# Taking every idle matmul out of a four-layer transformer kernel

**Profile.** How to read it: one execution, slowest core, us unless ns; L and a number is a source line. 1 busy time by engine, 2 the same in 40 slices (tenths; PEclk the granted TensorE clock), 3 DMA queues, 4 the chain that set the end, 5 groups by cost and what they waited for, 6 DMA issues and landing times. The chain is left out here.

```text
span 212.0 us, 6156 instructions; the slowest of 8 cores (209.0 to 212.0 us)
## 1 busy us (share of the span) xinstructions
PE 187.9 (89%) x2325; PEld 125.2 (59%) x2325; DVE 146.2 (69%) x466; ACT 142.0 (67%) x285; POOL 46.3 (22%) x97
## 2 busy tenths in 40 slices
PE   7767998999999999999989999998987768897764
PEld 5657733755666667567658576665756645444543
DVE  3779588699979967437889889974454558932231
ACT  5777766677877857784574876869974463896231
POOL 6247005709200101200133140240341200000120
PEclk9999999699999999999999999999999999999999
DMA  3799931000000000000000000000000000000000
GB/s 83 55 329 275 309 94 45 2 3 1 4 4 3 1 4 6 1 3 0 0 3 5 1 4 3 5 4 0 4 3 0 0 0 3 3 3 0 0 3 12
DMA packets 7227, 6.77 MB, mean 32 GB/s; under 512 B 1737, under 2 KB 6174, under 8 KB 7198
## 3 DMA queue, kind: packets, MB, share of 16 engines
q1 hardware_dynamic: 7198, 6.38, 11.5%
HBM read 5.67 MB, written 0.07 MB: 27 GB/s over the span
## 5 line engine op out<-in xcount | busy, mean ns | idle before, releaser
L838 ACT ACTIVATE probs<-st 128x512 f32<-128x512 f32 x120 | 65.1, 596 | 10.6 <-PE st L1413 8.5
L1140 DVE TENSOR_REDUCE nmax<-smax 128x1 f32<-128x512 f32 x80 | 50.4, 683 | 7.7 <-PE smax L1371 7.5
L1371 PE MATMUL smax<-kx,qx 64*128 64x512 bf16 (+3 forms) x144 | 39.6, 353 | 2.8 <-DMA qx<-parts 1.0
L1438 PE MATMUL o_acc<-probs,vx 128*9 128x128 f32 x864 | 34.1, 274 | 0.0
L1137 DVE CUSTOM_DVE_ANT_0 seen<-smax,causal 128x256 f32<-128x256 f32 (+3 forms) x64 | 28.5, 486 | 4.1 <-PE smax L1371 3.6
L1413 PE MATMUL st<-qx,kx 64*128 64x128 bf16 x416 | 30.9, 219 | 0.3
L1413 PEld LDWEIGHTS st<-qx,kx 64*128 64x128 bf16 x416 | 21.1, 95 | 5.7 <-ACT probs L838 2.0
L1438 PEld LDWEIGHTS o_acc<-probs,vx 128*9 128x9 f32 x864 | 18.0, 89 | 9.0 <-issue 4.1
L1371 PEld LDWEIGHTS smax<-kx,qx 64*128 64x128 bf16 x144 | 10.7, 93 | 19.7 <-issue 5.7
L779 POOL TENSOR_TENSOR rstd<-ve,minus_half 128x2 f32<-128x2 f32 (+1 forms) x12 | 7.6, 630 | 56.8 <-DVE ve L1054 33.0
L908 ACT ACTIVATE kx<-spare,edge 128x512 bf16<-128x512 f32 (+1 forms) x19 | 12.5, 666 | 6.4 <-PE spare L1561 6.1
(11 more groups left out here) (166 smaller groups left out, 305.1 us busy)
## 6 DMA issues: line engine op xcount, KB each, us to landing
wada<-in_wada SPq DMA_DIRECT2D x3, 384.0 KB, 10.8
row<-in_row_vecs SPq DMA_DIRECT2D x1, 896.0 KB, 10.3
wqkv<-in_wqkv SPq DMA_DIRECT2D x3, 192.0 KB, 10.5
qx<-parts SPq DMA_DIRECT2D x12, 48.0 KB
wup<-in_wup SPq DMA_DIRECT2D x2, 256.0 KB, 6.4
wdown<-in_wdown SPq DMA_DIRECT2D x2, 256.0 KB, 9.1
wup<-in_wup SPq DMA_DIRECT2D x1, 341.0 KB
x<-in_x SPq DMA_DIRECT2D x2, 128.0 KB, 3.1
```

The costliest lines, as they stand in the source:

```text
L838: nc.scalar.activation(probs[:, v % PROB_SLOTS, :], st[v % ST_BANKS][:, :], ACT.Exp, scale=SCALE).then_inc(exp_done, 1)
L1140: nc.vector.tensor_reduce(found, smax[i % MAX_BANKS][:, 0:w], AX.X, ALU.max, negate=True).then_inc(smax_free, 1)
L1371: mm(smax[i % MAX_BANKS][:, 0:n], qx[l % 2][rows_, h % PLACES, q_slice(j)], kx[l % 2][rows_, k_place(l, h), 0:n], start=True, stop=True).t ...
L1438: last = mm(o_bank(j, p)[VW * r:VW * r + HD + 1, 128 * g:128 * g + 128], vx[l % 2][:, H * kt + R * g + r, :], probs[:, v % PROB_SLOTS, 128 ...
```

**Starting point.**

- median of 3 runs: 214.31 us (213.89 to 216.22)
- the profiled execution: 213.8 us, span 212.0 us on the slowest core
- TensorE busy: 187.9 us (89%), 2325 matmuls
- VectorE busy: 146.2 us (69%)
- ScalarE busy: 142.0 us (67%)
- GpSimd busy: 46.3 us (22%)
- mean granted TensorE clock of the 8 cores: 0.984 to 1.000

**Computes.**

```
x = _L0_cond_ref(x, c, pos, ...)   # rmsnorm, q/k norm, rope, attention 512x512, SwiGLU (341)
x = _L1_cond_ref(x, c, ...)        # layernorm, causal attention, gelu MLP (512)
x = _L2_cond_ref(x, c, ...)        # layernorm, attention with 4 shared k/v heads, gelu MLP (512)
x = _L3_cond_ref(x, c, ...)        # layernorm, gelu(x W1) W2, gelu MLP (256)

# one layer, in short
sh1, sc1, g1, sh2, sc2, g2 = split(act(c) @ ada_w + ada_b, 6)
h = norm(x) * (1 + sc1) + sh1
x = x + g1 * (softmax(q(h) @ k(h).T * 8 ** -0.5) @ v(h)) @ wo
h = norm(x) * (1 + sc2) + sh2
x = x + g2 * mlp(h)
```

**Change tried.** The opening group is emptied, and so is the table of the groups behind stages. Nothing else is changed: the plan, the order of the real stages, the tiles and the semaphores stay. With an empty table no `heat` stage is planned, so the waits of those stages go as well. TensorE still waits for the tile `warm` once at the start.

```
-WARM = 28
-HEAT = {
-    ('ssm_out', 8, 3): 11, ('out', 8, 2): 5, ('split', 5, 2): 6, ('split', 6, 2): 5, ('max', 4, 7): 2, ('mods', 1): 4,
-    ('mods', 0): 15, ('qk_unit', 0): 6, ('hT', 8, 3, 0): 4, ('swiglu', 4, 0): 4, ('norm', 8, 3, 0): 3, ('norm', 8, 2, 1): 2,
-    ('norm', 3, 1, 0): 2, ('rope', 1): 4, ('qk_rows', 1): 3, ('modcol',): 1, ('v', 6, 2): 4, ('up', 8, 2, 1): 3,
-    ('max', 6, 1): 3, ('down', 8, 3): 4, ('up', 8, 2, 0): 2, ('mid', 5, 2): 4, ('split', 7, 2): 2, ('down', 7, 1): 6,
-    ('up', 7, 1, 0): 1, ('ssm', 8): 1, ('rep', 0, 0, 'k', 3): 1, ('norm', 0, 0, 0): 5, ('split', 3, 1): 2, ('max', 0, 3): 1,
-}
+WARM = 0
+HEAT = {}
```

**After the run.** Run time went up by 5.5%.

Without any idle matmul the kernel took 229.95 us (median of 4 runs, 225.94 to 230.51); the kernel before, timed beside it, took 214.10 us (213.53 to 216.22). The ratio is 1.0553, with a 95% interval of 1.0426 to 1.068; it compares the executions near the fastest of each kernel, so it stands for some 226 us (214.10 x 1.0553), and the median, like the profiled execution of 230.25 us, lies above that. The cores' spans in the profiled execution are 218.1 to 228.5 us (before 209.0 to 212.0).

What follows compares the result with a forecast made beforehand. The prediction took TensorE (89% busy) to bound the middle and a chain through all engines both ends. Its terms, +4.5 start, +2 before the last attention, +4 and -1 tail, -1.5 middle, gave +8, or 222 us (216.5 to 229).

Steps and rivals of the forecast that it cites:

- The step that the idle matmuls hold the engine's clock: Whole kernel: the 144 idle matmuls' own time lies mostly in gaps; what they may do is hold TensorE's clock.
- The start: Opening: first real matmuls at the low level, +1.5 to 2; from 20 us about 3 us at half speed, +3; together +4.5.
- The first sixteen projection matmuls: At 9.55 us: the 16 matmuls need about 4 us at the low clock, +1.5 to 2 us on the chain.
- The stretch from 155 to 181 us: Thinnest stretch before the last attention: TensorE loses 28 idle matmuls, and an expected drop costs +2 us.
- The tail: Last 19 us: remaining TensorE work would double at most, +4; idle matmuls on the chain give back about 1.
- The middle: Middle of the kernel, bound by TensorE: 15 idle matmuls go from a busy queue, -1.5 us.
- The way to 212 us: Rival: real work holds the clock behind the start, which hides behind loads and VectorE; chances 0.05 faster, 0.07 same.

**Why the prediction was right in its direction and too small in size.**

The main cause: with the idle matmuls gone, TensorE's granted clock falls from 2.4 to 1.2 GHz as the last attention begins. It comes back late within it on six cores (after 10 to 24 us) and at its very end on the other two (after some 31 us). Taking out only the 28 idle matmuls between 155 and 181 us made the kernel 4.2% slower (225.27 us, ratio 1.0424), while the 68 at the start alone cost 1.2% and the 35 in the tail 1.3%. Putting the 28 back alone brought the kernel without any from 229.95 to 221.52 us (ratio to the kernel before 1.025 instead of 1.0553).

- The forecast was 222 us (216.5 to 229), slower, since the clock would fall. It is slower by a ratio of 1.0553 (1.0426 to 1.068). That is 226 us, inside the range; the median of all executions, 229.95 us, lies 1 us above the range.
- The step that the idle matmuls hold the engine's clock holds. With all 144 kept in their places, but one column wide instead of 256, the kernel took 228.0 us, ratio 1.0597.
- The start was put at +4.5 us. The first maxima began 3.9 us later (26.1 to 30.0 us), and with only the start's idle matmuls out 4.4 us later. The first sixteen projection matmuls were put at about 4 us and took 3.35 instead of 2.02; six matmuls of 512 columns right ahead of the maxima took 2.72 instead of 1.51. This step was sized well.
- The stretch from 155 to 181 us was put at +2, as a drop of the clock, without saying how long it would last. This step was sized too small. The last attention took 21.28 us before on core 1 and 31.53 after, 5.3 us more as a mean over the cores. The only return of the clock that the forecast priced was the start's, about 3 us of work without gaps. Here TensorE was busy 30.13 of 31.53 us on core 1 at a granted clock of 0.51, and the quickest cores needed some 10 us. With only the 28 out the attention took 23.5 to 31.6 us; with 24 idle matmuls in one burst inside that attention in their place, the clock was at 1.00 right behind them and the attention took 25.8 to 27.2 us on all cores.
- That error also reaches further than one dip: how long a core keeps the low clock differs (three of eight lost 7.5 to 10.3 us in the last attention, the other five 2.5 to 4.5), and the slowest core sets the time, so the time follows the worst core and not the mean.
- The tail was put at +4 for the clock and -1 for idle matmuls saved. It grew by 2.7 us as a mean (18.4 to 21.1 us), and 8 down-projection matmuls grew from 0.91 to 1.72 us on the chain. The sum of the two, +3, holds.
- The middle was put at -1.5 for 15 idle matmuls gone from a busy queue. Between the first maxima and the fifth table load, 0.4 us were gained (+3.9 to +3.5). The term was too large. With only the start's idle matmuls out, and 13 of the 15 in place, 1.4 us were gained there all the same, so the removal of the 13 was not what gained them; what did is open. And where the 13 had stood a dip of the clock now came near 112 us on every core (0.79 to 0.86 granted between 104 and 116 us; 1.00 with the 13 in place). With the 28 late ones put back alone the dip came on three cores only: these took 117.1 to 119.8 us from the first maxima to the fifth table load, the five without it 115.4 to 115.8, the kernel before 117.4 in the mean. So the cores with the dip lost there what the others gained.
- The way to 212 us was that the real work holds the clock by itself. It does hold it within the last attention behind the burst, but it brings it back there only after 7 to 31 us, and it does not hold it in the thin stretches at the start, ahead of that attention and in the tail.

In the Trainium skill, TensorE: Matmul & The Clock Gate, section "What's actually happening", says that "the default state is throttled, and activity releases the throttle". The traces agree in kind: the 28 opening idle matmuls of the kernel before took 204 ns each and later ones 117, and the burst inside the last attention, too, brought the full clock. But a TensorE that the profile shows busy was not enough: on core 1 it was busy 30.13 of 31.53 us and stayed at the low level.

**What to carry to other kernels.**

Judge a filler by the granted clock of the stretch behind it, not by the gap that it fills: 28 idle matmuls of 117 ns, an estimated 3.3 us of TensorE in all, were worth 9 us when they alone were taken out (4.24% of 214.10 us) and 6.5 us when they alone were put back (1.0553 less 1.025). A stretch of work that keeps a clock may win it back late, so the place to guard is the thin stretch just ahead of such work. If the clock falls there anyway, one burst inside the work can pay even on the critical path: 24 matmuls in 3.62 us took the kernel from a ratio of 1.0424 to 1.0237. The small groups ahead of the work and in its first part, which keep the clock from falling, were still better: they are the kernel before. With one column instead of 256, fillers did nothing here.

**What the runs showed of the hardware.**

- A TensorE that the profile shows busy without gaps can stay at 1.2 GHz for 25 us and more: granted clock 0.50 from 174 to 205 us, with 29.88 of 31 us busy, on one core of the kernel without the 28 late idle matmuls. On two other cores of that execution the same work got its clock back after 7 and 10 us. The work was mostly score matmuls on 64 rows and value matmuls with 9 weight columns. Which of these properties matters was not tried.
- The same attention, entered at 2.4 GHz, kept that clock through all of it (granted 1.00 over 21 us on all eight cores of the kernel before). With the burst inside it, core 1 ran the attention's last 14 us at 1.00; on five of the eight cores without the burst the same work ran at 0.50 nearly to the end. So the state in which the work is met decides much of the clock that it gets.
- Idle matmuls in place make a fall less likely and shorter, but don't rule it out. With the late groups in place and the start's out, three cores of eight still fell inside the last attention, with the tail's out two, and with both and the middle's out three. Each time the clock was back within some 7 us, and the attention took 24.0 to 24.2 us.
- The row of granted clock can be wrong at the beginning of a trace. Core 3 of the kernel without idle matmuls shows 1.00 from 20 to 28 us, while its matmuls have the durations of the low level. Stretches and timeline of that core:

```profile
20.00:25.00 5.00, 5.00 (x25) 1.00 0.87 253
25.00:28.00 3.00, 3.00 (x9) 1.00 0.12 31
```

```profile
25.49 2.72 PE L1555 MATMUL spare<-parts,lay_k 128*128 128x512 bf16 x6
28.01 1.06 PE L1555 MATMUL spare<-parts,lay_q 128*128 128x128 bf16 x12
29.00 0.82 PE L1555 MATMUL spare<-parts,lay_k 128*128 128x512 bf16 x3
```

Six matmuls in 2.72 us is 453 ns each, three in 0.82 is 273. The clock rose between the two groups, and the row shows nothing of it. In the Trainium skill, TensorE: Matmul & The Clock Gate, section "Seeing it yourself", warns that these clock events have been observed to be unreliable on trn2; this core agrees. Durations of one form of matmul are the check.
